# Stage D of an attention and FP4 feed-forward kernel: gate/up of the next tile issued ahead of the down projection, PSUM evacuated in pairs by ScalarE

## What was changed

On TensorE, gate/up of tile gt now comes before transposes and down projection of tile gt-1, and a pair of chunks (four groups of eight matmuls) signals once, at its end. ScalarE copies the up chunks out of PSUM as well, so that SiLU of gate and the copy of up both land in a new SBUF tile with two halves (`pairbuf`, one half per pair); TensorE then waits for ScalarE's evacuation of a bank and not for VectorE's product. VectorE rounds tile gt first and adds the down result of tile gt-1 after it. The load of tile gt waits for the store of tile gt-2 instead of gt-1. The functions that count semaphore values are adapted (left out below).

```diff
-            sl = g2sb("sl", [128, 1024], F32)
...
+            pairbuf = g2sb("pairbuf", [128, 2, 2048], F32)
...
                             if gt >= 2:
-                                sync.wait_ge(sp.h, spD + gt)
-                                sync.wait_ge(stn.h, gatechunk(gt - 2, 5))
+                                sync.wait_ge(sp.h, spD + gt - 1)
+                                sync.wait_ge(stn.h, pairv(gt - 2, 2))
...
+                            if gt <= NTOT - 1:
+                                tensor.wait_ge(ld.h, ldv(gt))
+                                for pq in range(3):
+                                    m = None
+                                    for sub in range(4):
+                                        if pq >= 1:
+                                            tensor.wait_ge(ss.h, spair(gt, pq - 1, sub))
+                                        elif gt >= 1:
+                                            tensor.wait_ge(ss.h, spair(gt - 1, 2, sub))
+                                        k = sub % 2
+                                        ci = 2 * pq + k
+                                        i0, iw = nic_chunks[ci]
+                                        if sub < 2:
+                                            dst, w_src = gbank[k][:, 0:iw], wgqT
+                                        else:
+                                            dst = psU[:, 0:iw] if k == 0 else psB[:, 512:512 + iw]
+                                            w_src = wuqT
+                                        for c in range(NKC):
+                                            m = tensor.matmul(dst, xqb[gt % 2][:, 128 * c:128 * (c + 1)],
+                                                              w_src[:, c, i0:i0 + iw],
+                                                              start=(c == 0), stop=(c == NKC - 1))
+                                    stn.inc(m)
...
                             if gt >= 1:
                                 tensor.wait_ge(sv.h, quantdonev(gt - 1))
...
                                 tensor.wait_ge(ss.h, evacv(gt - 1, 2))
+                                if gt >= 2:
+                                    tensor.wait_ge(sv.h, addsv(gt - 2))
...
-                            if gt <= NTOT - 1:
-                                tensor.wait_ge(ld.h, ldv(gt))
-                                for ci, (i0, iw) in enumerate(nic_chunks):
-                                    if ci >= 2:
-                                        tensor.wait_ge(sv.h, hmultv(gt, ci - 2))
-                                    elif gt >= 1:
-                                        tensor.wait_ge(sv.h, hmultv(gt - 1, ci + 4))
...
                     @blk.scalar
...
+                            if gt <= NTOT - 1:
+                                for pq in range(3):
+                                    scal.wait_ge(stn.h, pairv(gt, pq))
+                                    if gt * 3 + pq >= 2:
+                                        ppq = gt * 3 + pq - 2
+                                        scal.wait_ge(sv.h, hmultv(ppq // 3, 2 * (ppq % 3) + 1))
+                                    pb2 = pairbuf[:, (gt * 3 + pq) % 2, :]
+                                    iwA = nic_chunks[2 * pq][1]
+                                    iwB = nic_chunks[2 * pq + 1][1]
+                                    gbA = gbank[0]
+                                    gbB = gbank[1]
+                                    ss.inc(scal.activation(pb2[:, 0:iwA], gbA[:, 0:iwA], AF.Silu))
+                                    ss.inc(scal.activation(pb2[:, 512:512 + iwB], gbB[:, 0:iwB], AF.Silu))
+                                    ss.inc(scal.copy(pb2[:, 1024:1024 + iwA], psU[:, 0:iwA]))
+                                    ss.inc(scal.copy(pb2[:, 1536:1536 + iwB], psB[:, 512:512 + iwB]))
...
                     @blk.vector
...
+                            if gt <= NTOT - 1:
+                                if gt >= 2:
+                                    vec.wait_ge(stn.h, tgroup(gt - 2, 2))
+                                for pq in range(3):
...
+                                    vec.wait_ge(ss.h, spair(gt, pq, 2))
+                                    sv.inc(vec.tensor_mul(sc2[:, 0:iwA], pb2[:, 0:iwA], pb2[:, 1024:1024 + iwA]))
+                                    vec.wait_ge(ss.h, spair(gt, pq, 3))
+                                    sv.inc(vec.tensor_mul(sc2[:, iwA:iwA + iwB], pb2[:, 512:512 + iwB],
+                                                          pb2[:, 1536:1536 + iwB]))
+                                    pw = iwA + iwB
+                                    _emit_quant(vec, sc2[:, 0:pw], pw // 16, bstats,
+                                                sc3, sc4, sc5, sc6,
+                                                hq2[:, gt % 2, pair_cols[pq][0]:pair_cols[pq][0] + pw], sv)
                             if gt >= 1:
                                 vec.wait_ge(stn.h, down_done(gt - 1))
...
-                                        sv.inc(vec.tensor_tensor(sc2[:, pw:pw + iw],
-                                                                 sl[:, 512 * (ci % 2):512 * (ci % 2) + iw],
-                                                                 ub[:, uoff:uoff + iw], ALU.mult))
```

More of the change, by code:

```diff
@@ L840, in build_nc @@
             g2a.close()
+            pairbuf = g2sb("pairbuf", [128, 2, 2048], F32)
+            import os as _os
+            if _os.environ.get('KPRINT'):
+                print('sbuf free bytes/partition during D:', nc.sbuf_bytes_remaining)
             nic_chunks = [(0, 512), (512, 512), (1024, 512), (1536, 512), (2048, 512), (2560, 256)]
+            pair_cols = [(0, 1024), (1024, 1024), (2048, 768)]
             NTOT = NSEQ * NT if stage >= 7 else 0
@@ L845, in build_nc, with pairv, spair @@
             pp = [sc0, sc1]
-            rows = [ (s * SEQ + 128 * tt) for s in range(NSEQ) for tt in range(NT) ]
+            rows = [(s * SEQ + 128 * tt) for s in range(NSEQ) for tt in range(NT)]
             svD, ssD, stnD, ldD, soutD, spD = sv.v, ss.v, stn.v, ld.v, sout.v, sp.v
             def cpf(gt):
-                return stnD + (10 * gt - 4 if gt >= 1 else 0)
+                v = stnD
+                for g in range(gt):
+                    v += (3 if g <= NTOT - 1 else 0) + (4 if g >= 1 else 0)
+                return v
             def csf(gt):
-                return ssD + (9 * gt - 3 if gt >= 1 else 0)
+                v = ssD
+                for g in range(gt):
+                    v += (12 if g <= NTOT - 1 else 0) + (3 if g >= 1 else 0)
+                return v
             def cvf(gt):
-                return svD + (65 * gt - 2 if gt >= 1 else 0)
-            def gatechunk(gt, ci):
-                return cpf(gt) + (4 if gt >= 1 else 0) + ci + 1
+                v = svD
+                for g in range(gt):
+                    v += (63 if g <= NTOT - 1 else 0) + (2 if g >= 1 else 0)
+                return v
+            def pairv(gt, pq):
+                return cpf(gt) + pq + 1
             def tgroup(gtm1, g):
-                return cpf(gtm1 + 1) + g + 1
+                gt = gtm1 + 1
+                return cpf(gt) + (3 if gt <= NTOT - 1 else 0) + g + 1
             def down_done(gtm1):
-                return cpf(gtm1 + 1) + 4
-            def siluv(gt, ci):
-                return csf(gt) + (3 if gt >= 1 else 0) + ci + 1
+                return tgroup(gtm1, 2) + 1
+            def spair(gt, pq, k):
+                return csf(gt) + 4 * pq + k + 1
             def evacv(gtm1, g):
-                return csf(gtm1 + 1) + g + 1
+                gt = gtm1 + 1
+                return csf(gt) + (12 if gt <= NTOT - 1 else 0) + g + 1
             def hmultv(gt, ci):
                 pq, k = ci // 2, ci % 2
-                return cvf(gt) + (2 if gt >= 1 else 0) + 21 * pq + k + 1
+                return cvf(gt) + 21 * pq + k + 1
             def quantdonev(gt):
-                return cvf(gt) + (2 if gt >= 1 else 0) + 63
+                return cvf(gt) + 63
             def addsv(gtm1):
-                return cvf(gtm1 + 1) + 2
+                return cvf(gtm1 + 1) + 63 * (1 if gtm1 + 1 <= NTOT - 1 else 0) + 2
             def ldv(gt):
@@ L907, in _ @@
                             assert stn.v == cpf(gt), (gt, stn.v, cpf(gt))
+                            if gt <= NTOT - 1:
[20 more added lines that the diff above has]
+                                    stn.inc(m)
+                                    assert stn.v == pairv(gt, pq)
                             if gt >= 1:
@@ L931, in _ @@
                                 stn.inc(m)
-                            if gt <= NTOT - 1:
-                                tensor.wait_ge(ld.h, ldv(gt))
-                                for ci, (i0, iw) in enumerate(nic_chunks):
-                                    if ci >= 2:
-                                        tensor.wait_ge(sv.h, hmultv(gt, ci - 2))
-                                    elif gt >= 1:
```

(6 more changed lines are left out.)

## The program it belongs to

```python
def fp4_quant_dequant(x):                 # blocks of 16 along the last dimension
    scale = max(max(abs(xb)) / 6.0, 1e-12)
    idx = searchsorted(_MID, abs(xb / scale))
    return _GRID[idx] * sign(xb) * scale

gate = fp4_linear(x, w_gate)              # 1024 -> 2816
y = fp4_linear(x, w_up)                   # 1024 -> 2816
h = silu(gate) * y
return fp4_linear(h, w_down)              # 2816 -> 1024
```

## The kernel as it stood

| | |
|---|---|
| median of 3 runs (lowest to highest) | 6118.15 us (6050.61 to 6138.92) |
| the profiled execution's own time | 6081.82 us |
| its span, slowest core (all cores) | 6080.2 us (6035.2 to 6080.2) |
| PE busy | 2204.2 us (36%) |
| DVE busy | 3870.7 us (64%) |
| ACT busy | 610.2 us (10%) |
| 4400 to 5600 us (stage D): PE, DVE, ACT busy | 480.59, 664.35, 75.51 us of 1200 |
| granted TensorE clock there | 0.66 |

### Its profile

How to read it: one execution, slowest core, us unless ns; L and a number is a source line. 1 busy time by engine, 2 the same in 40 slices (tenths; PEclk the granted TensorE clock), 3 DMA queues, 4 the chain that set the end, 5 groups by cost and what they waited for, 6 DMA issues and landing times.

```text
span 6080.2 us, 38239 instructions; the slowest of 8 cores (6035.2 to 6080.2 us)
## 1 busy us (share of the span) xinstructions
PE 2204.2 (36%) x12373; PEld 1077.1 (18%) x12373; DVE 3870.7 (64%) x4521; ACT 610.2 (10%) x1238; POOL 185.4 (3%) x249
## 2 busy tenths in 40 slices
PE   1664466644500000000234343434434343434343
PEld 0223422234200000000111111111111121111111
DVE  3883348833499999999664655556464646465555
ACT  0222202222000000000000000000000000000000
POOL 0001100011000000000000000000000000000000
PEclk9775577755755555555667666666666666666666
DMA  4121142111300000000000000000000000000000
GB/s 80 63 65 51 48 132 66 59 56 46 128 28 28 25 28 28 26 25 26 13 12 18 9 18 9 18 18 9 18 9 18 9 18 9 18 9 18 9 18 12
DMA packets 86044, 196.59 MB, mean 32 GB/s; under 512 B 42295, under 2 KB 42311, under 8 KB 85847
## 3 DMA queue, kind: packets, MB, share of 16 engines
q1 hardware_dynamic: 59304, 93.42, 5.6%
q0 software_dynamic: 26544, 100.74, 5.3%
HBM read 135.41 MB, written 67.12 MB: 33 GB/s over the span
## 4 chain that ended last, share of the span: by engine, by line
DVE 28%; PE 13%; issue 4%; DMA 4%; ACT 2%; DVEq 1%; SPq 0%; ACTq 0%; POOLq 0%; POOL 0%
PE psA L927 6%; DVE sc L69 5%; DVE sc L65 5%; DMA sc<-partial_dram 3%; PE psQ L944 2%; DVE sc L58 2%; DVE sc L60 2%; DVE sc L76 2%; DVE bstats L51 2%; DVE sc L71 2%; DVE sc L996 2%; PE psT L918 2%; ACT hqT L962 1%; DMA out<-sc 1%; PE psU L948 1%
## 5 line engine op out<-in xcount | busy, mean ns | idle before, releaser
L65 DVE SCALAR_TENSOR_TENSOR sc<-sc 128x1024 f32<-128x1024 f32 (+1 forms) x588 | 688.3, 1171 | 63.4 <-DVE sc L62 1.4
L69 DVE SCALAR_TENSOR_TENSOR sc<-sc 128x1024 f32<-128x1024 f32 (+1 forms) x588 | 688.2, 1170 | 63.1 <-DVE sc L69 1.4
L825 PE MATMUL psT<-ident,wq_bf 128*128 128x128 bf16 x528 | 67.1, 306 | 1262.2 <-DVE wq_bf L78 1262.2
L918 PE MATMUL psT<-ident,hq 128*128 128x128 bf16 x704 | 90.3, 306 | 1040.6 <-DVE hq L78 960.7
L983 DVE TENSOR_TENSOR sc<-psA,sc 128x512 f32<-128x512 f32 x32 | 22.1, 692 | 600.8 <-PE psA L927 600.8
L927 PE MATMUL psA<-wdqT,hqT 128*128 128x512 bf16 x1408 | 383.2, 442 | 33.1 <-ACT hqT L962 33.1
L996 DVE TENSOR_TENSOR sc<-sl,psU 128x512 f32<-128x512 f32 x96 | 65.6, 683 | 509.0 <-ACT sl L972 509.0
L944 PE MATMUL psQ<-wgqT,sexp 128*128 128x512 bf16 x384 | 144.1, 543 | 414.0 <-DVE sc L996 243.8
L944 PE MATMUL psQ<-wgqT,attn_tm 128*128 128x512 bf16 x384 | 141.6, 535 | 406.2 <-DVE sc L996 243.4
L825 PEld LDWEIGHTS psT<-ident,wq_bf 128*128 128x128 bf16 x528 | 50.9, 137 | 1278.4 <-issue 1278.4
L918 PEld LDWEIGHTS psT<-ident,hq 128*128 128x128 bf16 x704 | 67.5, 136 | 1063.8 <-issue 1063.8
(11 more groups left out here) (161 smaller groups left out, 4242.7 us busy)
## 6 DMA issues: line engine op xcount, KB each, us to landing
sc<-xin SPq DMA_DIRECT2D x64, 512.0 KB
qkv_dram<-qkv_tile POOLq DMA_DIRECT2D x32, 768.0 KB
partial_dram<-sc POOLq DMA_DIRECT2D x32, 512.0 KB
sc<-partial_dram SPq DMA_DIRECT2D x32, 512.0 KB
out<-sc POOLq DMA_DIRECT2D x32, 512.0 KB, 2.9
wrow<-wg SPq DMA_DIRECT2D x22, 512.0 KB
wrow<-wu SPq DMA_DIRECT2D x22, 512.0 KB
xqT_dram<-xqTst POOLq DMA_DIRECT2D x32, 256.0 KB
```

The lines of the kernel that those rows point to most:

```text
L65: sv.inc(vec.scalar_tensor_tensor(L[:, 0:n], a2[:, 0:n], c, L[:, 0:n], ALU.is_gt, ALU.add))
L69: sv.inc(vec.scalar_tensor_tensor(S[:, 0:n], a2[:, 0:n], c, S[:, 0:n], ALU.is_gt, ALU.add))
L918: m = tensor.transpose(psT[:, 128 * c:128 * (c + 1)], hq2[:, (gt - 1) % 2, 128 * (8 * g + c):128 * (8 * g + c + 1)], ident[:])
```

## On the chip

New time over old: 0.9105, so faster.

| | before | after |
|---|---|---|
| median (lowest to highest) | 6092.2 us (6037.42 to 6138.92), 10 runs | 5533.04 us (5516.91 to 5559.25), 10 runs |
| ratio, 95% interval | | 0.9105 (0.9072 to 0.9138) |
| profiled execution, span | 6081.82, 6080.2 us | 5516.23, 5514.6 us |
| PE, DVE, ACT busy | 2204.2, 3870.7, 610.2 us | 2106.5, 3865.9, 682.8 us |
| first product to first product of the next tile, mean of tiles 3 to 32, by core | 96.3 to 98.3 us | 79.4 to 79.8 us |

The last two rows are worked out from the start times of the products in the timelines of the cores. VectorE has the same work as before, to 5 us; what went is time in which it waited.

A forecast was written before the change was run, and what follows sets the result against it. VectorE's loop per tile, with the load still waiting for the store, was taken as the bound: 58.9 + 1.3 + 9.9 + 9.7 + 2.2 = 82.0 us. Saving 30 x 17 + 30 = 540 us gave 5580 us, range 5500 to 5650.

The forecast's parts named there:

- What stays on the chain: Stage D: load of tile gt waits for the store, which follows VectorE's adds after rounding; gate/up waits for the load.
- a kernel in which the load does not bind: Stage D alternative: a tile would cost about 61 us, the whole some 4,950 us; program waits say the load binds.
- The sum: Stage D, one tile on VectorE's loop after the change: 82.0 us, 17 us less than 98.96.
- Products and rounding: VectorE's multiplying and rounding of one tile: 58.9 us, which is 61.7 less the 2.77 us wait for the second chunk.
- adds: VectorE's two adds of the down result, after rounding the next tile: 1.3 us a tile.
- Store and load round: From VectorE's adds through store and load to the first gate matmul: 9.9 us a tile, staying on the loop.
- ScalarE after the pair: SiLU, SiLU and a copy on ScalarE before the first product: about 2.2 us a tile, an estimate.
- The first pair: TensorE's first gate/up pair of a tile, signalling only after all four groups: 9.7 us.
- The second tile: Start of stage D: the first two tiles have their inputs at once, so tile 1 follows without bubble, saving some 30 us.
- The slower case: Each pair waits for its matmuls and evacuation: 24 us more, 106 us a tile, some 6,330 us; slower by over 2%: 0.03.

## Looking back

### Why the prediction was right

**Main cause.** Transposes and down projection of a tile, with the PSUM copies between them, held VectorE up for 18.9 us a tile. With gate/up of the next tile issued first, TensorE does them under VectorE's rounding and is done 28 us before VectorE wants the result, so it doesn't wait there in any tile but the last. A tile of the feed-forward stage went from 97.0 to 79.7 us in the mean over the profiled cores (98.96 to 80.70 us in one tile of each), the kernel from 6092.2 to 5533.04 us (ratio 0.9105, 0.9072 to 0.9138). That it is the order, and not ScalarE's copies, is shown: the new order alone, with the load wait that it needs and products straight from PSUM, took 5482.77 us (0.9031), and pairs and copies alone, in the old order, took 6141.3 us (1.0109).

**What stays on the chain: right.** The prediction said that the load of a tile would still be waited for, since it follows the store, which follows the adds, which VectorE does only after rounding. VectorE waits 19.6 us a tile there. With a third buffer for the partial result it waits there in no tile from the second on, a tile takes 60.1 us, and the kernel 4932.17 us. The prediction gave 61 us and 4950 us for a kernel in which the load does not bind. One thing it passed over: the two alternating buffers tie only the load of the partial result to the store. Gate/up reads the other load, the tile's input, whose buffer the store doesn't touch. The program has SyncE wait for the store before it issues either load, and TensorE wait for both. The input load ahead of that wait, with TensorE waiting for it alone, could take the term off the chain without a third buffer; no run tried it.

**The sum.** The forecast was 82.0 us a tile and 17 saved; the mean over the profiled cores is 79.7 us and 17.3 saved (97.0 before). Products and rounding (58.9 forecast, 58.9 mean) and adds (1.3, 1.3) were right. Three terms were too large. Store and load round: 9.9 forecast, 8.6 mean, because the forecast took it from a core whose load landed later: in that row 5.75 us pass from the issue of the load to the first gate matmul, on cores 2 to 7 of the same run about 4.2. ScalarE after the pair: 2.2 forecast, 1.8 measured in one tile, as its instructions start 0.5 us apart when nothing stands between them. The first pair: 9.7 forecast, 9.8 in that tile, some 9.1 in the mean (10.9 from the first gate matmul to the product, less 1.8).

The saving came out all the same because the too long load round stood in the tile before as well, so it cancels in the difference. What decides the difference is 18.6 us of transposes and down projection and 3.0 us of waits inside products and rounding gone, against a first pair that takes 4.4 us longer to reach VectorE (6.5 to 10.9). In all 540 us were forecast and 559 measured. Of the 47 us between the forecast's 5580 and the measured 5533, 26 are the baseline, whose median stood at 6118.15 when the forecast was made and at 6092.2 over ten runs; the sum was 19 us short.

**The second tile: nearly right.** Its inputs wait for no store, and its first product follows the first tile's in 59.1 us where it took 83.0 to 83.6: 24 us saved, 30 forecast.

**The slower case did not come.** In it the pair buffers give no lead, so that VectorE waits for every pair, at 106 us a tile. The later pairs of a tile show no wait on VectorE.

**What the prediction left out.** The relaxed load wait is worth something by itself: the old order with that wait alone took 5706.62 us (0.9398), because then the load leaves the chain and transposes and down projection stay. The old order with the early load takes 85.0 us a tile, the new order with the late load 79.7. Neither is the sum of the two, since the new order puts the adds behind the rounding and with two buffers ties the load down again. And the evacuation in pairs was counted only in the new total, not as a loss. One signal for four groups and three ScalarE instructions stand before the first product. Against the new order alone they put it at 10.9 in place of 6.8 us after the first gate matmul and gave back 2.7 of waiting for the second chunk (means over tiles and cores). The mean tile is 1.3 us longer (79.7 for 78.4), and the time 0.8% (0.9105 against 0.9031, each to its own runs of the kernel before).

**VectorE won nothing from the copies.** A product of 128x512 took 681 ns with one operand in PSUM and 685 with both in SBUF (medians of 96). The Trainium skill (VectorE: DVE Perf Modes, The perf-mode tier table) has the fp32 form of this operation in its slowest mode from either memory; the trace agrees. Whether the pair buffers' lead is needed once the third buffer is there was not tried: with the reorder alone the down projection ends 12.4 us ahead of the adds, with the pairs 28.3.

### What to carry to other kernels

Write one loop's chain down as terms and ask of each buffer which earlier step frees it: a reorder that hides one term can tie another transfer to a later step, and with one buffer more that term goes too (79.7 to 60.1 us a tile here). Ask also which of the loads behind one wait the next step really reads. Two relaxations that each shorten the same chain need not add up, so measure each alone. Here an evacuation that frees PSUM early was worth nothing, as no wait for a bank lay on the chain, and the joint signal for several groups delayed the first consumer.

### What was not expected of the hardware

The time for the same load to land differed by core. In the kernel before it was, from issue to the first gate matmul, 5.35 and 5.58 us (medians) on cores 0 and 1 and 4.2 to 4.3 on cores 2 to 7; in the kernel after 4.2 to 4.5 on all. Kernel before, core 3 (the row of core 1 has 4592.60 for the load's issue and 4598.35 for the matmul):

```profile
4405.40 0.57 SPq L900 DMA_DIRECT2D sc<-partial_dram  x1
4409.44 3.43 PE L944 MATMUL psQ<-wgqT,attn_tm 128*128 128x512 bf16 x8 [9.62 <-DMA sc<-partial_dram]
```

No run isolates why. The Trainium skill (DMA: Bandwidth & Descriptors, Anatomy of one DMA) has about 2.0 us plus the bytes at 436 GB/s for one DMA that GpSimd issues, an estimate of 3.2 us for the store's 512 KB. The profile has 2.9 us for it, 0.3 less than the estimate, and the measurement holds.

In the kernel after TensorE starts each tile at half its clock. Stretches of the kernel after, core 0: the first group after its idle time, and the last two groups of the pair (us, busy by engine, then granted clock, DMA share, GB/s):

```profile
4462.00:4465.00 3.00, 3.00 (x8) 1.08 (x9) 0.00 (x0) 0.00 (x0) 0.00 (x0) 0.50 0.00 0
4468.00:4472.00 4.00, 3.72 (x18) 1.47 (x15) 0.00 (x0) 0.13 (x1) 0.00 (x0) 1.00 0.00 0
```

That is 1.2 GHz after 38.26 us of idling and 2.4 GHz for the later groups: eight matmuls take 3.57 us, and then 1.89. In the old order with the early load the down projection ran right into gate/up at a granted clock of 1.00, each group took 1.89 us, and the first product came 4.1 us after the first add. In the tile shown the low clock thus costs some 2.75 us of the chain (3.57 + 2.96 less 2 x 1.89). It does not last as long in every tile: the first two groups take 5.4 us from start to start in the mean over all tiles and cores, against 3.45 at the full clock, so 2.0 us a tile. With the third buffer a group after 8.05 us of idling still took 3.57 us, and VectorE waited for none, so there the clock costs nothing.
